# Cross attention with a 4-bit FFN: weight copies over two PSUM banks, and another order for the last tile

**Profiler page.** One profiled execution on the slowest core, in us unless ns is written; L12 is line 12 of the kernel. 1 busy time (PEld: TensorE's weight loads), 2 busy tenths in 40 slices (PEclk: granted clock), 3 DMA queues, 4 the chain that ended last, 5 costly groups with the idle time before them and its releaser, 6 DMA issues.

```text
span 795.0 us, 11268 instructions
## 1 busy us (share of the span) xinstructions
PE 756.7 (95%) x3393; PEld 467.5 (59%) x3393; DVE 617.8 (78%) x989; ACT 579.4 (73%) x1062; POOL 613.4 (77%) x484
## 2 busy tenths in 40 slices
PE   3787899999999999999999999999999999999997
PEld 2563566665666566665666656665666656554554
DVE  7567988688877878788787888778786886767774
ACT  3498786868885887958877687858969587557563
POOL 3668788788877987879787888779787886676565
PEclk9899999999999999999999999999999999999999
DMA  5022113062012341122220530122210302010001
GB/s 162 27 72 62 41 34 86 8 127 80 6 49 39 94 81 40 20 77 51 80 54 14 119 80 27 27 80 54 80 45 16 73 29 52 1 27 20 35 0 54
DMA packets 78789, 42.21 MB, mean 53 GB/s; under 512 B 65918, under 2 KB 66441, under 8 KB 78729
## 3 DMA queue, kind: packets, MB, share of 16 engines
q1 hardware_dynamic: 78729, 41.50, 21.2%
HBM read 17.89 MB, written 8.39 MB: 33 GB/s over the span
## 4 chain that ended last, share of the span: by engine, by line
PE 80%; DVE 9%; ACT 4%; issue 3%; DMA 2%; SPq 1%; POOL 1%; ACTq 0%; DVEq 0%
PE psG L463 17%; PE psG L464 16%; PE psD L395 9%; PE psD L393 9%; PE psD L394 9%; PE psA L393 6%; PE psA L395 6%; PE psA L394 6%; DMA planesT<-ctx_planes 1%; DVE bn L902 1%; DVE part_a L984 1%; DVE part_b L984 1%; DMA gu_words<-_ffn_gate_up_packed_dram 1%; DVE x L1015 1%; DVE neg_max L931 1%
## 5 line engine op out<-in xcount | busy, mean ns | idle before, releaser
L1866 POOL TENSOR_TENSOR gate_up<-part_a,part_b 128x512 f32<-128x512 f32 x176 | 246.5, 1400 | 118.8 <-DVE h L992 72.1
L463 PE MATMUL psG<-xT_hi,gateupT 128*128 128x512 f16 x704 | 270.2, 384 | 7.4 <-DVE part_a L984 4.6
L464 PE MATMUL psG<-xT_lo,gateupT 128*128 128x512 f16 x704 | 266.8, 379 | 0.0
L1477 ACT ACTIVATE part_a<-psG,gu_scale 128x512 f32<-128x512 f32 x176 | 120.3, 683 | 87.3 <-PE psG L464 70.0
L393 PE MATMUL psD<-down_hi,h_hi 128*128 128x512 f32 x352 | 179.2, 509 | 0.1
L984 DVE SCALAR_TENSOR_TENSOR part_b<-psG,gu_scale,part_b 128x512 f32<-128x512 f32 x176 | 131.4, 746 | 59.3 <-ACT part_b L1477 42.5
L984 DVE SCALAR_TENSOR_TENSOR part_a<-psG,gu_scale,part_a 128x512 f32<-128x512 f32 x176 | 131.1, 745 | 39.1 <-ACT part_a L1477 31.5
L463 PEld LDWEIGHTS psG<-xT_hi,gateupT 128*128 128x128 f16 x704 | 68.1, 97 | 146.8 <-issue 65.8
L1477 ACT ACTIVATE part_b<-psG,gu_scale 128x512 f32<-128x512 f32 x176 | 119.7, 680 | 34.8 <-PE psG L464 34.5
L395 PE MATMUL psD<-down_lo,h_hi 128*128 128x512 f32 x352 | 139.1, 395 | 0.0
L394 PE MATMUL psD<-down_hi,h_lo 128*128 128x512 f32 x352 | 138.5, 393 | 0.0
(11 more groups left out here) (102 smaller groups left out, 1163.7 us busy)
## 6 DMA issues: line engine op xcount, KB each, us to landing
x_sb<-in_x_dram SPq DMA_DIRECT2D x16, 512.0 KB, 3.7
ctx_sb<-in_ctx_dram SPq DMA_DIRECT2D x16, 512.0 KB, 3.9
out_dram<-x SPq DMA_DIRECT2D x7, 1024.0 KB, 4.6
out_dram<-x SPq DMA_DIRECT2D x4, 256.0 KB, 2.0
gu_words<-_ffn_gate_up_packed_dram SPq DMA_DIRECT2D x1, 704.0 KB, 7.5
xT_hi<-xn_hi SPq DMA_TRANSPOSE x32, 2.5
xT_lo<-xn_lo SPq DMA_TRANSPOSE x32, 2.5
planesT<-ctx_planes SPq DMA_TRANSPOSE x26, 4.3
```

The lines of the kernel that those rows point to most:

```text
L463: nc.tensor.matmul(sum_bank(m, t, n)[:, :], w, xT_hi[m % 2][:, g, :], start=True, stop=False)
L464: nc.tensor.matmul(sum_bank(m, t, n)[:, :], w, xT_lo[m % 2][:, g, :], start=False, stop=True).then_inc(group_sums, 1)
L1477: nc.scalar.activation(part, sum_bank(m, t, n)[:, :], ACT.Copy, scale=gu_scale[:, g, k, t:t + 1]).then_inc(even_scaled, 1)
L1866: nc.gpsimd.tensor_tensor(gate_up[:, k, :], part_a[:, k, :], part_b[:, k, :], ALU.add).then_inc(gate_up_done, 1)
```

**Timings so far.**

| | before |
|---|---|
| median of 3 executions (range) | 797.88 us (797.31 to 801.3) |
| the profiled execution's own time / its span | 797.09 us / 795.0 us |
| busy TensorE (matmuls) / VectorE / ScalarE / GpSimd | 95% / 78% / 73% / 77% |
| one VectorE multiply and add of a psG bank, 128x512 (L984) | 0.745 us |
| one weight copy by ScalarE (L1505): count, median | 22, 0.605 us |
| one low part of down weights by VectorE (L1059): count, median | 11, 0.678 us |
| granted TensorE clock, mean | 0.994 |

**Reference program.**

```python
def xattn(q, k, v):                      # q = layernorm(x), k = v = ctx_2048
    scaled = jnp.einsum('bsd,bse->bde', q, k) / sqrt(512)
    attn = jax.nn.softmax(scaled, axis=1)
    return jnp.einsum('bde,bse->bsd', attn, v)

def ffn(x, ...):
    w_gu = _dequant_fp4(gate_up_packed, gate_up_scales, 128)   # [2816, 512]
    w_down = _dequant_fp4(down_packed, down_scales, 128)       # [512, 1408]
    gate_up = jnp.einsum('bsh,oh->bso', x, w_gu)
    gate, up = gate_up[..., :I], gate_up[..., I:]
    h = jax.nn.silu(gate) * up
    y = jnp.einsum('bsi,hi->bsh', h, w_down)
    return y / jnp.sqrt(jnp.mean(y * y, axis=-1, keepdims=True) + 1e-6)

x = x + xattn(_layernorm(x), ctx_2048, ctx_2048)
x = x + ffn(_layernorm(x), ...)
```

**Modification.**

`psD` becomes one tensor of four banks. `copy_weights` and `down_rest` take two neighbouring banks in one instruction where a pair begins at an even bank, and one bank otherwise; the wait and the count of the semaphore go by two. In the last tile of the last macro, VectorE adds the last two up sums to part_a itself, in place of ScalarE, VectorE and GpSimd in turn; the product, h_hi and h_lo are made in two halves of 256 columns, h_lo by VectorE in place of GpSimd, and TensorE goes through the last eight `down` in another order. `is_last(m)` is true for the last macro.

```diff
+    HALVES = [slice(0, MACRO_ROWS // 2), slice(MACRO_ROWS // 2, MACRO_ROWS)]
...
-        psD = [es.enter_context(nc.psum_tensor(f"psD{i}", [P, D], F32)) for i in range(RT)]
+        def is_last(m):
+
+            return isinstance(m, int) and m == MACROS - 1
+
+        psD_all = es.enter_context(nc.psum_tensor("psD", [P, RT, D], F32))
+        psD = [psD_all[:, i, :] for i in range(RT)]
...
+        def tiles_of(first, end, use):
+
+            at = first
+            while at < end:
+                n = 2 if (use + at - first) % 2 == 0 and at + 1 < end else 1
+                yield at, n
+                at += n

...
             def down(m, t, rt):

-                if rt == 0:
+                if is_last(m) and t == T - 1:
+                    if rt % J == 0:
+                        pe.wait_ge(last_h_lo_done, rt // J + 1)
+                elif rt == 0:
                     pe.wait_ge(h_lo_done, m * T + t + 1)
...
-            for t in (T - 2, T - 1):
-                for rt in range(RT):
-                    down(MACROS - 1, t, rt)
+            for rt in range(J):
+                down(MACROS - 1, T - 2, rt)
+            for rt in range(J):
+                down(MACROS - 1, T - 1, rt)
+            for rt in range(J, RT):
+                down(MACROS - 1, T - 2, rt)
+                down(MACROS - 1, T - 1, rt)
...
+            def last_up_sum(n):
+
+                m, t, g = MACROS - 1, T - 1, n % G
+                dve.wait_ge(group_sums, m * GROUP_SUMS + t * 2 * G + n + 1)
+                if n == 2 * G - 2:
+                    dve.wait_ge(odd_scaled, m * HALF_SUMS + t * G + G - 1)
+                else:
+                    dve.wait_ge(last_up_done, 1)
+                nc.vector.scalar_tensor_tensor(out=part_a[:, 1, :], in0=sum_bank(m, t, n)[:, :],
+                                               scalar=gu_scale[:, g, 1, t:t + 1], in1=part_a[:, 1, :],
+                                               op0=ALU.mult, op1=ALU.add).then_inc(last_up_done, 1)
+
+            def last_times_up():
+
+                dve.wait_ge(last_up_done, 2)
+                dve.wait_ge(silu_done, MACROS * T)
+                for cols in HALVES:
+                    nc.vector.tensor_tensor(h[:, cols], h[:, cols], part_a[:, 1, cols], ALU.mult).then_inc(h_done, 1)
+
+            def last_h_low():
+                t = T - 1
+                for i, cols in enumerate(HALVES):
+                    dve.wait_ge(h_hi_done, MACROS * T + i)
+                    nc.vector.tensor_tensor(h_lo[:, t % HBUF, cols], h[:, cols], h_hi[:, t % HBUF, cols].bitcast(F32),
+                                            ALU.subtract).then_inc(last_h_lo_done, 1)
...
             def down_rest(c, k):

                 g0, g1 = DN_CHUNKS[c]
-                for g in range(g0 + 2 * k, min(g0 + 2 * k + 2, g1)):
+                for g, n in tiles_of(g0 + 2 * k, min(g0 + 2 * k + 2, g1), 2 * T + g0 + 2 * k):
                     use = 2 * T + g
-                    dve.wait_ge(down_hi_done, g + 1)
-                    nc.vector.scalar_tensor_tensor(out=down_lo[:, g, :], in0=psD[use % RT][:, :], scalar=WEIGHT_UNIT,
-                                                   in1=down_hi[:, g, :].bitcast(F32), op0=ALU.mult,
-                                                   op1=ALU.subtract).then_inc(down_lo_done, 1)
+                    dve.wait_ge(down_hi_done, g + n)
+                    nc.vector.scalar_tensor_tensor(out=down_lo[:, g:g + n, :], in0=psD_all[:, use % RT:use % RT + n, :],
+                                                   scalar=WEIGHT_UNIT, in1=down_hi[:, g:g + n, :].bitcast(F32),
+                                                   op0=ALU.mult, op1=ALU.subtract).then_inc(down_lo_done, n)

             def gate_up_scales():
...
-                scale_odd(m, 10, 7)
+                if not is_last(m):
+                    scale_odd(m, 10, 7)
                 silu(m, 10)
+                if is_last(m):
+                    last_up_sum(2 * G - 2)
+                    last_up_sum(2 * G - 1)
...
-            times_up(MACROS - 1, T - 1)
+            last_times_up()
+            last_h_low()
...
+            def last_h_high():
+                m, t = MACROS - 1, T - 1
+                act.wait_ge(down_done, down_users(m, t))
+                for i, cols in enumerate(HALVES):
+                    act.wait_ge(h_done, MACROS * T + i)
+                    nc.scalar.activation(h_hi[:, t % HBUF, cols], h[:, cols], ACT.Copy).then_inc(h_hi_done, 1)
...
-                    for t in range(t0, t1):
+                    for t, n in tiles_of(t0, t1, 2 * t0 + k * (t1 - t0)):
                         use = 2 * t0 + k * (t1 - t0) + t - t0
-                        act.wait_ge(weights_turned, use + 1)
-                        nc.scalar.activation(gateupT[:, :, k, t * P:(t + 1) * P],
-                                             psD[use % RT][:, :].rearrange("p (g o) -> p g o", g=G),
-                                             ACT.Copy, scale=WEIGHT_UNIT).then_inc(gu_copied, 1)
+                        act.wait_ge(weights_turned, use + n)
+                        nc.scalar.activation(
+                            gateupT[:, :, k, t * P:(t + n) * P].rearrange("p g (u o) -> p u g o", u=n),
+                            psD_all[:, use % RT:use % RT + n, :].rearrange("p u (g o) -> p u g o", g=G),
+                            ACT.Copy, scale=WEIGHT_UNIT).then_inc(gu_copied, n)
                 else:
                     g0, g1 = DN_CHUNKS[c - len(GU_CHUNKS)]
-                    for g in range(g0 + 2 * k, min(g0 + 2 * k + 2, g1)):
+                    for g, n in tiles_of(g0 + 2 * k, min(g0 + 2 * k + 2, g1), 2 * T + g0 + 2 * k):
                         use = 2 * T + g
-                        act.wait_ge(weights_turned, use + 1)
-                        nc.scalar.activation(down_hi[:, g, :], psD[use % RT][:, :], ACT.Copy,
-                                             scale=WEIGHT_UNIT).then_inc(down_hi_done, 1)
+                        act.wait_ge(weights_turned, use + n)
+                        nc.scalar.activation(down_hi[:, g:g + n, :], psD_all[:, use % RT:use % RT + n, :], ACT.Copy,
...
-                scale_even(m, 10, 6)
+                if not is_last(m):
+                    scale_even(m, 10, 6)
                 tanh(m, 10)
                 if ahead:
...
-                add_parts(m, 10, 1)
+                if not is_last(m):
+                    add_parts(m, 10, 1)
...
-            h_low(MACROS - 1, T - 1)
```

More of the change, by code:

```diff
@@ L239, in xattn_ffn_kernel @@
         h_lo_done = sem("h_lo_done")
+        last_up_done = sem("last_up_done")
+        last_h_lo_done = sem("last_h_lo_done")
         down_done = sem("down_done")
@@ L1501, in copy_weights @@
                     t0, t1 = GU_CHUNKS[c]
-                    for t in range(t0, t1):
+                    for t, n in tiles_of(t0, t1, 2 * t0 + k * (t1 - t0)):
                         use = 2 * t0 + k * (t1 - t0) + t - t0
-                        act.wait_ge(weights_turned, use + 1)
-                        nc.scalar.activation(gateupT[:, :, k, t * P:(t + 1) * P],
-                                             psD[use % RT][:, :].rearrange("p (g o) -> p g o", g=G),
-                                             ACT.Copy, scale=WEIGHT_UNIT).then_inc(gu_copied, 1)
+                        act.wait_ge(weights_turned, use + n)
[3 more added lines that the diff above has]
+                            ACT.Copy, scale=WEIGHT_UNIT).then_inc(gu_copied, n)
                 else:
                     g0, g1 = DN_CHUNKS[c - len(GU_CHUNKS)]
-                    for g in range(g0 + 2 * k, min(g0 + 2 * k + 2, g1)):
+                    for g, n in tiles_of(g0 + 2 * k, min(g0 + 2 * k + 2, g1), 2 * T + g0 + 2 * k):
                         use = 2 * T + g
-                        act.wait_ge(weights_turned, use + 1)
-                        nc.scalar.activation(down_hi[:, g, :], psD[use % RT][:, :], ACT.Copy,
-                                             scale=WEIGHT_UNIT).then_inc(down_hi_done, 1)
+                        act.wait_ge(weights_turned, use + n)
+                        nc.scalar.activation(down_hi[:, g:g + n, :], psD_all[:, use % RT:use % RT + n, :], ACT.Copy,
+                                             scale=WEIGHT_UNIT).then_inc(down_hi_done, n)
             def ffn(m, attend, ahead):
@@ L1812, in _ @@
             ffn(MACROS - 1, False, False)
-            h_high(MACROS - 1, T - 1)
+            last_h_high()
             for rt in range(RT):
```

**Effect.** The edit hardly moved the run time (+0.25%).

The changed kernel took 802.41 us (median of 20 executions, 798.68 to 803.49), the kernel before 799.73 us (20 executions, 797.31 to 801.3) beside it. The ratio is 1.0025, with a 95% interval of 1.0014 to 1.0037: the change costs about 2 us. The profiled execution took 798.68 us, with a span of 796.9 us, against 797.09 and 795.0 us before.

A forecast was written before the change was run, and what follows sets the result against it. TensorE was taken to bound the kernel except at its two ends, where the change acts. The terms 0.2 - 0.2 - 0.3 gave about 0.3 to 0.5 us less than 797.88: 797.4 us, between 796.1 and 798.7.

The forecast's parts named there:

- 0.3 us gained at the end: Last tile and last stores: earlier last square and more spread stores, 0.2 to 0.4 us gained, summed as 0.3.
- the last stores: End of the kernel: the last stores are spread more, part of a gain of 0.2 to 0.4 us.
- The pair copies: Start, gate and up weights: TensorE turns two banks after the last release, not one; 0.2 us later.
- The down copies give back 0.2 us: Down weights: five pair copies each on ScalarE and VectorE give back about 0.2 us.
- The last tile's start: Last tile on TensorE: can begin once h_lo comes at 785.6 us, instead of at 786.88.
- Its end: Last tile: TensorE's last matmul begins at about 789.7 us (789.55 before), last square at about 790.1 (790.28 before).
- The way named for the other side: Three weight chunks, macro 0: pairs delay first attention mixes, hand-written orders lose a further microsecond; 799.2 us, no own chance.

**Why the prediction was wrong.**

The forecast was 0.3 to 0.5 us less than the 797.88 us of before, with a range from 796.1 to 798.7 us. Measured was a ratio of 1.0025 (1.0014 to 1.0037), 2 us more, or 799.9 us on that base; the kernel before, measured again beside it, had a median of 799.73 us, so times are compared by their ratio and not with the range alone. The main cause lies behind the last computation: the new last tile makes VectorE's program five instructions longer (1,600 instead of 1,595 in the traces, 1,608 and 1,603 in the compiled programs), and with that its last instruction load of 8,192 B comes earlier and falls into the last store of the result. From VectorE's last result to the end it takes 3.55 us instead of 2.47, so 1.08 us of the 2. Five idle waits in VectorE's program of the kernel before, with no other change, gave the same end, 3.54 us; 30 idle waits in the changed kernel moved the load ahead of the store and gave 2.47 us.

The forecast added three terms: 0.2 us lost at the start, 0.2 us given back by the down copies, 0.3 us gained at the end. Measured were 0.5 us lost, at most 0.1 us given back, and 0.28 us lost up to the last square; the 1.08 us behind it stood in no term. That the time stayed within 0.5% of before, as was thought likely (0.93), came from all these terms being small, and not from a right sum.

- **The step that failed most: the last stores.** It took them as part of a gain of 0.2 to 0.4 us, since they are spread more, and put instruction loads at nothing without a reason. Measured from VectorE's last result to the end, they cost 1.08 us more. The diff does add instructions to VectorE; where a load starts can't be seen from it.
- **The pair copies: right in direction, too small.** It said that a pair starts only when both banks are turned and that both come free together, which costs 0.2 us. Measured in four kernels with pairs: 0.49 to 0.52 us between 44.5 and 58.6 us, where most gate and up weights are turned and copied, against 0.00 and 0.01 us in two without. The weights come in three chunks; a tenth of a microsecond of the loss comes at the end of the first and 0.4 in the second, where ScalarE waits 0.76 us for two turned banks and TensorE then 0.73 and 0.30 us for two released ones. The overhead was mis-sized as well: it was taken as 0.12 us a copy, from the 0.605 us that one copy lasts and the 0.49 us between two, but that difference is overlap: two copies in a row start less than one length apart. Two pair copies start 0.90 us apart (45.42 and 46.32 us), where two single ones took 0.95 us (45.62 to 46.58 us): 0.05 us saved a pair. The Trainium skill (Perfetto Trace Analysis, Optimizing Scalar/DVE Operations) gives ScalarE about 51 ns of data-access overhead an instruction on PSUM, and says that a part of the profiled latency overlaps with the next instruction. The trace agrees with both: 0.05 us, and copies of 0.605 us that follow each other in under 0.49 us.
- **The down copies give back 0.2 us: this failed.** From the matmul at 58.6 us to the one at 105.4 us, where they are, the changed kernel moved by -0.01 us, the four others with pairs by -0.01 to -0.06, and two kernels without pairs by +0.06 and +0.09: about 0.1 us between them at most.
- **The last tile's start: right.** Forecast was that h_lo of tile 9 holds up silu, and that TensorE begins tile 10, the last one, at 785.6 us. It began at 786.23 us; without the 0.46 us by which this part of the kernel came late as a whole, that is 785.77 us.
- **Its end: this step failed.** The last square "would start at about 790.1" instead of 790.28 us; it started at 791.03 us, 790.57 us without those 0.46 us. The squares of the first row tiles were taken to start as soon as these are done, but the squares wait for a running count of all `down`, set for the old order. In the new order the fifth of eight ends only when tile 9 of the third row tile is done, so the first square starts at 788.62 us, and at 0.80 us for each of the four, ScalarE sets the end: 0.28 us later than before. With the counts set to the new order this became 0.02 us less than before, and with the old order of `down` 0.37 us less, the whole gain of the chained sums and halves.
- **The way named for the other side** (waiting for pairs costs a further microsecond in macro 0, 799.2 us) did not happen: with the pairs alone the kernel was 1.0006 times as long (0.9991 to 1.0021), 0.5 us.

**What to carry to other kernels.**

This kernel ends when its last store has landed, and the load of instructions that fell into this store cost 1.08 us, more than anything that was changed in the last computation: look for packets of the instruction queue in the last microseconds, and if one is there, try a few idle instructions more or less in the stream that it follows. When the order of work on one engine is changed, go through every wait on a running count that this work raises; it may be safe and still be met too late. Wider copies out of a ring of four PSUM banks halve the number of stages in flight; here each pair saved ScalarE 0.05 us, and waiting for two banks cost TensorE 0.5 us over the chunks. Nor do the pairs shorten the programs: with the pairs alone the traces hold as many instructions of ScalarE (1,901) and of VectorE (1,595) as before: ScalarE has 15 copies fewer and 15 semaphore instructions more.

**What the runs showed of the hardware.**

One instruction load of 8,192 B, which takes 0.31 us, held up the end of a 256 KB store by 1.08 us. Half of it is in the packets: from VectorE's last result to the end of the last packet it took 1.70 to 1.71 us in the three kernels without a load there and 2.20 to 2.22 us in the five with it, and in each of these five the last data packet of the store starts only when the load has ended. The other half comes after the last packet: 0.76 us to the end of the span without, 1.33 to 1.34 us with it. The Trainium skill (DMA: Bandwidth & Descriptors, Anatomy of one DMA), which tells it for DMAs that GpSimd issues, puts most of a DMA's fixed cost into the receipt that its last write has landed. The stores here are issued by SyncE; whether the 0.76 us after the last packet are of this kind, and why they become 1.34 us, no run here shows.

The load came 1.77 to 1.79 us after VectorE's last result in the five kernels whose trace holds 1,600 instructions of VectorE, 1.80 us after the end of the span in the two with 1,595, and 5.34 us ahead of the last result in the one with 1,630. That it is VectorE's load follows from this and from the two runs that only lengthened VectorE's program; which of its instructions starts it was not tried. The number of such loads stays the same, 34 in every trace.
